# Features stationary and 512 mask rows moving in a seven-product adjacency kernel, with degrees counted from the masks

**Profiler page.** One profiled execution on the slowest core, in us unless ns is written; L12 is line 12 of the kernel. 1 busy time (PEld: TensorE's weight loads), 2 busy tenths in 40 slices (PEclk: granted clock), 3 DMA queues, 4 the chain that ended last, 5 costly groups with the idle time before them and its releaser, 6 DMA issues. The chain is left out here.

```text
span 908.4 us, 18518 instructions
## 1 busy us (share of the span) xinstructions
PE 894.4 (98%) x7726; PEld 755.3 (83%) x7726; DVE 638.1 (70%) x1238; ACT 379.6 (42%) x325; POOL 93.6 (10%) x122
## 2 busy tenths in 40 slices
PE   7999899999999999999999999999999999999997
PEld 5555488888888888888888888888888888888886
DVE  5999866777676666667776676666666677667763
ACT  3999853333333333333333333333333333333320
POOL 3888830000000000000000000000000000000000
PEclk9999999999999999999999999999999999999999
DMA  6586779999999999999999999999999999999940
GB/s 214 174 287 235 267 249 417 398 409 405 377 378 374 377 385 380 382 379 371 366 376 373 365 376 367 379 374 389 374 391 359 380 376 368 375 371 371 372 198 13
DMA packets 61506, 312.76 MB, mean 344 GB/s; under 512 B 6896, under 2 KB 8304, under 8 KB 28656
## 3 DMA queue, kind: packets, MB, share of 16 engines
q1 hardware_dynamic: 60880, 311.06, 87.9%
q10 hardware_dynamic: 544, 0.52, 0.2%
HBM read 294.78 MB, written 16.78 MB: 343 GB/s over the span
## 5 line engine op out<-in xcount | busy, mean ns | idle before, releaser
L635 PE MATMUL banks<-t,operands 128*128 128x257 f16 x7168 | 786.2, 272 | 0.1
L635 PEld LDWEIGHTS banks<-t,operands 128*128 128x128 fp8e4 x7168 | 695.3, 97 | 91.1 <-issue 0.3
L478 ACT ACTIVATE plain<-stage,few 128x2048 uint8<-128x2048 int32 x128 | 256.1, 2002 | 312.7 <-DMA stage<-in_adj_dram 311.4
L714 DVE TENSOR_SCALAR operands<-stage 128x2048 uint8<-128x2048 int32 x128 | 156.6, 1230 | 33.7 <-DMA stage<-in_adj_dram 33.6
L729 DVE TENSOR_TENSOR operands<-plain,operands 128x1024 uint32<-128x1024 uint32 x64 | 78.5, 1226 | 73.2 <-PE banks L635 67.3
L745 DVE TENSOR_TENSOR work<-banks,work 128x512 f32<-128x512 f32 x32 | 22.1, 692 | 134.2 <-ACT work L529 134.2
L577 PE MATMUL banks<-t,xh 128*128 128x512 f16 x384 | 87.6, 379 | 1.0 <-DVE xh L695 1.0
L732 DVE TENSOR_TENSOR operands<-plain,operands 128x1024 uint32<-128x1024 uint32 x64 | 78.2, 1222 | 0.0
L577 PEld LDWEIGHTS banks<-t,xh 128*128 128x128 f16 x384 | 37.5, 98 | 40.1 <-DVE xh L695 1.2
L529 ACT ACTIVATE work<-banks 128x516 f32<-128x516 f32 x32 | 19.2, 600 | 99.8 <-PE banks L635 99.8
L533 ACT ACTIVATE work<-banks 128x256 f32<-128x256 f32 x31 | 11.9, 383 | 82.1 <-PE banks L635 82.1
(11 more groups left out here) (78 smaller groups left out, 360.1 us busy)
## 6 DMA issues: line engine op xcount, KB each, us to landing
stage<-in_adj_dram SPq DMA_DIRECT2D x256, 1024.0 KB, 9.2
xh<-in_x_dram SPq DMA_DIRECT2D x32, 256.0 KB, 8.6
own<-out_dram SPq DMA_DIRECT2D x32, 256.0 KB, 10.0
out_dram<-xh SPq DMA_DIRECT2D x31, 256.0 KB, 5.7
t<-in_x_dram SPq DMA_DIRECT2D x30, 256.0 KB, 4.6
out_dram<-operands SPq DMA_DIRECT2D x22, 256.0 KB, 2.5
out_dram<-work SPq DMA_DIRECT2D x10, 256.0 KB, 2.2
plain<-in_x_dram SPq DMA_DIRECT2D x2, 256.0 KB, 5.4
```

The costliest lines, as they stand in the source:

```text
L478: act.activation(plain[:, i % 2, b - A12, :].bitcast(U8), stage[:, b, :], ACT.Sigmoid, bias=steep, scale=STEEP, saturate=False).then_inc(f ...
L635: mm = pe.matmul(banks[:, n, 0:width], bytes_of[:, k, :], t16[:, KQ * h + k, SLOT[n], 0:width], start=(h == 0 and k == 0), stop=(h == 1 an ...
L714: dve.tensor_scalar(operand(i, o).bitcast(U8), stage[:, b, :], 0.0, float(MINUS_ONE_BYTE), ALU.is_gt, ALU.mult).then_inc(formed_v, 1)
```

**Timings so far.**

- median of 3 runs: 909.55 us (909.51 to 910.0)
- the profiled execution's own time: 910.26 us
- its span: 908.4 us
- TensorE matmul busy: 894.4 us (98%)
- of these, the masks' matmuls (L635, 7168): 786.2 us, idle before them 0.1 us
- TensorE weight load busy: 755.3 us (83%)
- VectorE busy: 638.1 us (70%)
- ScalarE busy: 379.6 us (42%)
- GpSimd busy: 93.6 us (10%), all of it in the first 130 us
- DMA: 312.76 MB, mean 344 GB/s

**Task.**

```python
h = jnp.maximum(_layernorm(x, axis=-1), 0.0)
mask = (adj > 0).astype(x.dtype)
deg = jnp.sum(mask, axis=1, keepdims=True)
agg = mask @ h / jnp.maximum(deg, 1.0)
self_f = h @ W_self + b_self
nb_f = agg @ W_nb + b_nb
out = concatenate([self_f, nb_f], -1) @ W_comb + b_comb
x = x + relu(out)
```

**Patch.** A round now covers 512 row pairs, and there are 8 rounds of 8 parts of the sum (again 64 steps of four 1 MB blocks). z is the stationary operand, its high and its low half one after the other, and 512 columns of mask bytes move; the products come out with features on the partitions and rows along the columns. The degree no longer comes from a column of ones: VectorE masks the signs off two operands and adds the other two masks, GpSimd adds the bytes up over the 8 parts of a round, ScalarE casts the sum to float16, and TensorE sums it over the partitions into 8 partitions by 128. One round later VectorE inverts that, and two transfers write it out and spread it over all partitions. The stage holds six blocks in place of four, and the plain masks are kept once in place of twice. The own term, x and the output are laid out turned; the own term's projection is split into matmuls of 256 columns. The x and own-term loads and the stores of a round go out from ScalarE's queue, 1 MB each. The last two steps interleave their products.

The core of the diff:

```diff
-HALVES_OF_K = 2
-STEPS = PAIRS * HALVES_OF_K
+ROUNDS = 8
+PARTS = 8
+STEPS = ROUNDS * PARTS
+K_TILES = 4
+ROWS = 512
+BLOCKS_HELD = 6
...
             def product(r, part, n):
...
-                width = D + 1 if n in ONES_OF else D
-                bytes_of = operand(i, OPERAND[n]).bitcast(FP8).rearrange("p (k m) -> p k m", k=KQ)
-                for k in range(KQ):
-                    mm = pe.matmul(banks[:, n, 0:width], bytes_of[:, k, :], t16[:, KQ * h + k, SLOT[n], 0:width],
-                                   start=(h == 0 and k == 0), stop=(h == 1 and k == KQ - 1))
+                bytes_of = operand(i, OPERAND[n]).bitcast(FP8).rearrange("p (k m) -> p k m", k=K_TILES)
+                for k in range(K_TILES):
+                    for low in range(2):
+                        mm = pe.matmul(banks[:, n, :], t16[:, K_TILES * part + k, SLOT[n], low * P:(low + 1) * P],
+                                       bytes_of[:, k, :], start=(part == 0 and k == 0 and low == 0),
+                                       stop=(part == PARTS - 1 and k == K_TILES - 1 and low == 1))
                 mm.then_inc(product_done, 1)
+            def sum_total(r):
+                if r > 0:
+                    pe.wait_ge(deg_held, r)
+                pe.wait_ge(pick_set, 1)
+                pe.wait_ge(total_cast, r + 1)
+                for b in range(8):
+                    mm = pe.matmul(banks[0:8, DEGREES, 0:P], pick[:, b, :], total_16[:, b, :], start=(b == 0), stop=(b == 7))
+                mm.then_inc(summed, 1)
+            for s in range(STEPS - 2):
+                r, part = divmod(s, PARTS)
+                for at, n in enumerate(ORDER):
+                    product(r, part, n)
+                    if part == 0 and r > 0 and at == 1:
+                        sum_total(r - 1)
...
             def project(j):
...
                 for t in range(2):
-                    steps = [(half, i, w) for half in range(HALVES) for i, w in TERMS]
                     for at, (half, i, w) in enumerate(steps):
-                        mm = pe.matmul(pair_ps[j % RING][:, t, :].rearrange("p (a n) -> p a n", a=2), h_t[:, j % RING, i, t, half, :],
-                                       w12[:, w, half, :].rearrange("p (a n) -> p a n", a=3)[:, 0:2 + t:1 + t, :],
+                        pe.matmul(into[:, 1, t * D:(t + 1) * D], h_t[:, j % RING, i, t, half, :],
+                                  w12[:, w, half, (1 + t) * D:(2 + t) * D], start=(at == 0), stop=(at == len(steps) - 1))
+                for f in range(2):
+                    for at, (half, i, w) in enumerate(steps):
+                        mm = pe.matmul(into[:, 0, f * D:(f + 1) * D].rearrange("p (t m) -> p t m", t=2),
+                                       w12[:, w, half, W_OWN + f * P:W_OWN + (f + 1) * P], h_t[:, j % RING, i, :, half, :],
                                        start=(at == 0), stop=(at == len(steps) - 1))
...
+            def prepare(i):
+                dve.wait_ge(formed_v, 2 * (i + 1))
+                if i >= 1:
+                    dve.wait_ge(counted, i)
+                else:
+                    dve.wait_ge(h_turned, PAIRS)
+                dve.tensor_scalar(counts[:, :, :], operands[:, i % 2, PLACE_OF[O3]:PLACE_OF[O3] + 2, :], SIGN_OFF, None,
+                                  ALU.bitwise_and).then_inc(absolute, 1)
+                if i >= 2:
+                    dve.wait_ge(product_done, 7 * (i - 1))
+                if i == 0:
+                    dve.wait_ge(formed_p, 2)
+                else:
+                    dve.wait_ge(formed_s, 2 * i)
+                dve.tensor_tensor(operands[:, i % 2, 0:2, :], plain[:, :, :], twice(a11), ALU.bitwise_xor
+                                  ).then_inc(operand_ready, 1)
+                dve.tensor_tensor(operands[:, i % 2, 2:4, :], plain[:, :, :], twice(a22), ALU.bitwise_xor
+                                  ).then_inc(operand_ready, 1)
+                dve.wait_ge(absolute, i + 1)
+                dve.tensor_tensor(counts_2, counts_2, plain_2, ALU.add).then_inc(joined, 1)
+                dve.scalar_tensor_tensor(operand(i, O1), a22, SIGN_OFF, a11, ALU.bitwise_and, ALU.bitwise_xor
+                                         ).then_inc(operand_ready, 1)
...
+            for s in range(STEPS - 2):
+                r, part = divmod(s, PARTS)
+                base = {n: 7 * s + at + 1 for at, n in enumerate(ORDER)}
+                prepare(s + 1)
+                form(s + 2, A22)
+                form(s + 2, A11)
+                if part == PARTS - 1:
+                    take_outer(r, base)
+                    take_inner(r, base)
+                if part == 0 and r > 0:
+                    hold_degree(r - 1)
+                    invert(r - 1)
+                if part == 2 and r > 0:
+                    add_to_own(r - 1)
+                if part == 4 and r > 0:
+                    add_x(r - 1)
...
+            def add_up(i):
+                r, part = divmod(i, PARTS)
+                pool.wait_ge(joined, i + 1)
+                pool.tensor_tensor(counts_4[:, :, 0:2, :], counts_4[:, :, 0:2, :], counts_4[:, :, 2:4, :], ALU.add
+                                  ).then_inc(quartered, 1)
+                pool.wait_ge(quartered, i + 1)
+                if part == 0:
+                    if r > 0:
+                        pool.wait_ge(total_cast, r)
+                    pool.tensor_tensor(total_4, counts_4[:, :, 0, :], counts_4[:, :, 1, :], ALU.add).then_inc(counted, 1)
+                else:
+                    pool.tensor_tensor(counts_4[:, :, 0, :], counts_4[:, :, 0, :], counts_4[:, :, 1, :], ALU.add
+                                      ).then_inc(halved, 1)
+                    pool.wait_ge(halved, i - r)
+                    pool.tensor_tensor(total_4, total_4, counts_4[:, :, 0, :], ALU.add).then_inc(counted, 1)
...
+            def store_inverse(r):
+                act.wait_ge(inverted, r + 1)
+                act.wait_ge(own_loaded, (r + 1) * DONE)
+                act.dma_start(scratch(r), degree).then_inc(inverse_stored, DONE)
+            def load_rdeg(r):
+                act.wait_ge(inverse_stored, (r + 1) * DONE)
+                if r > 0:
+                    act.wait_ge(scaled, 2 * r)
...
+                act.dma_start(rdeg, out[r, 0:1, 0:2, :].to_broadcast([P, 2, ROWS])).then_inc(rdeg_loaded, DONE)
...
+            def load_again(r):
+                act.wait_ge(own_added, 2 * (r + 1))
+                act.dma_start(work, x_turned[r, :, :, :]).then_inc(x_again, DONE)
...
+            dve.wait_ge(product_done, LAST_BASE + 14)
+            dve.wait_ge(own_added, 2 * r + 3)
+            halves = slice(0, ROWS // 2), slice(ROWS // 2, ROWS)
+            for n, at in enumerate(halves):
+                dve.tensor_tensor(work[:, 2, at], banks[:, M7, at], rdeg[:, 0, at], ALU.mult).then_inc(m7_scaled, 1)
+            for n, at in enumerate(halves):
+                dve.wait_ge(m7_scaled, n + 1)
+                dve.tensor_tensor(own[:, 0, at], own[:, 0, at], work[:, 2, at], ALU.subtract).then_inc(own_added, 1)
+            for n, at in enumerate(halves):
+                dve.wait_ge(relued, 2 * r + 4 + n)
+                dve.tensor_tensor(x_end[:, 0, at], x_end[:, 0, at], own[:, 0, at], ALU.add).then_inc(x_added, 1)
```

More of the change, by code:

```diff
@@ L11 @@
 U8 = mybir.dt.uint8
+U16 = mybir.dt.uint16
 ALU = mybir.AluOpType
@@ L76, with place_of, loads_of @@
 A22, A11, A12, A21 = range(4)
[L79 to L83, removed]
+BLOCKS_HELD = 6
+LOADED = [(i, b) for i in range(3) for b in (A22, A11, A12, A21)] + [
+    (i, b) for i in range(3, STEPS) for b in (A12, A21, A22, A11)]
+TURN_OF = {block: n for n, block in enumerate(LOADED)}
+def place_of(i, b):
+    return TURN_OF[i, b] % BLOCKS_HELD
+def loads_of(i, b):
+    return TURN_OF[i, b] // BLOCKS_HELD + 1
+FORM_STEPS_V = {25: A22, 26: A11}
+PLAIN_STEPS_V = {27: A12, 28: A21}
+NEXT_STEPS_V = {29: A22, 30: A11}
+PREPARE_STEP = 31
 X_AHEAD = 14
 LOAD_STEPS = {10: A22, 11: A11, 13: A12, 15: A21}
-NEXT_LOADS = {20: (1, A22), 22: (1, A11), 23: (1, A12), 25: (1, A21), 27: (2, A22), 29: (2, A11)}
+NEXT_LOADS = {17: (1, A22), 19: (1, A11), 27: (1, A12), 28: (1, A21), 30: (2, A22), 31: (2, A11)}
+LAST_BASE = 7 * (STEPS - 2)
 TURNS_AFTER = {1: (2, 3), 2: (4,), 3: (5,), 4: (6, 7)}
@@ L118, in sem @@
             return ctx.enter_context(nc.semaphore(name))
[L121 to L128, removed]
+        t16 = sb("t16", [P, PAIRS, 7, D], F16)
@@ L129, in graph_layer @@
+        stage = sb("stage", [P, BLOCKS_HELD, SPAN], I32)
+        operands = sb("operands", [P, 2, 7, WORDS], U32)
+        plain = sb("plain", [P, 2, WORDS], U32)
+        counts = sb("counts", [P, 2, WORDS], U32)
+        arena = sb("arena", [P, 6 * D + 3 * KEPT], F32)
+        total = sb("total", [P, 2, ROWS // 4], U32)
+        pick = sb("pick", [P, 8, 8], F16)
         ident = sb("ident", [P, P], F32)
         few = sb("few", [P, 272], F32)
-        x_again = xh[:, 0:4 * D].rearrange("p (n d) -> p n d", n=2)
```

(179 more changed lines are left out.)

400 lines of the change are left out of this document (154 added, 246 removed).

**Predicted.** TensorE was taken to bound the kernel: 909.5 - 13 (matmuls) + 4 (degree sums) + 1 (split projections) + 1 (tail) = 902.5 us, 8 times in 10 between 895 and 922, if VectorE and GpSimd keep up.

**Outcome.** Faster: a run takes 0.74% less time than it did.

| | before | after |
|---|---|---|
| median | 909.77 us (4 runs, 909.51 to 910.09) | 902.87 us (4 runs, 902.23 to 904.73) |
| span of the profiled execution | 908.4 us | 900.2 us |
| TensorE matmul busy | 894.4 us, 7726 matmuls | 887.6 us, 4598 matmuls |
| the masks' matmuls | 786.2 us | 775.1 us |
| VectorE busy | 638.1 us | 741.8 us |

The ratio is 0.9926, 95% interval 0.9914 to 0.9938. The profiled execution after is also the fastest of its four runs (902.23 us).

What follows compares the result with a forecast made beforehand.

Steps and rivals of the forecast that it cites:

- the terms for it: Masks' stage on TensorE: 13 us saved by halving the matmuls, less 4 us added for the degree sums.
- TensorE sets the time where the change acts: Masks' stage, 300 to 400 us: TensorE busy throughout at full clock, 112 matmuls and 12.25 us a step.
- 3584 matmuls at the spacing of the 512-column projections, 773 us in place of 786: Masks' matmuls on TensorE: halved count, same columns, 215.8 ns each as in the early stage, 13 us saved.
- Degree sums on TensorE, 4 us: Added TensorE work: 64 matmuls of 128 columns to sum the degrees, some 4 us more.
- Projections split, 1 us: Projections on TensorE: each goes from 12 into 24 matmuls, some 1 us more in all.
- The tail, 1 us longer: After TensorE's end: VectorE, ScalarE, VectorE again and a 256 KB store, 1 us added to the earlier 4.75.
- The early stage as before, but for the projections: Before the masks: the sum changes nothing there except some 1 us more for the split projections.
- VectorE's step 9.0 us: VectorE in each step: forms, exclusive ors, product-one operand, mask, add and round's end take 9.0 us, within 12.1.
- The rival, a ring of 11.5 to 12.6 us: VectorE and GpSimd in each step: at 12.6 us, 64 steps end near 931 us; chance of slower 0.26.
- The transfers carry the same bytes: DMA transfers: the same bytes as before, in longer rows; no time added for them.

**Why the prediction was right, and where its terms were off.**

The predicted 902.5 us came out at 902.87 us. The main cause of the measured outcome is that the masks' stage, which TensorE fills from end to end, needs half as many matmuls, each with its weight load, for the same masks. Run as two 256-column matmuls each, with everything else of the change in place, they took the whole gain back: 910.45 us, against 902.87 us for the change and 909.77 us for the kernel before.

That the sum came so near is in part luck. In the profiled executions the stage gained 7.4 us where the terms for it made 9 (13 less 4), the tail cost 2.2 us where 1 was put, and the start came 3.0 us earlier where the split projections were to cost 1. The last miss, 4.0 us, covers the other two, 1.6 and 1.2, and its size varies from one execution to the next: between the medians the whole gain is 6.9 us, between the profiled spans 8.2.

- *TensorE sets the time where the change acts.* Right. The masks' matmuls have no idle time ahead of them before or after, and with GpSimd's adds cut to a few words, which frees VectorE for some 11 us of every 100, the time stays at 903.43 us and the masks' stage at 778.9.
- *3584 matmuls at the spacing of the 512-column projections, 773 us in place of 786.* The mechanism is right, the gain 1.2 us smaller: they are spaced 216.07 ns, so 774.4 us, -11.8 us in place of -13. The Trainium skill, "TensorE: Matmul & The Clock Gate", section "Back-to-back issue gap", gives the gap of a single matmul at full clock as N/2.4 + 2.5 ns, and some 131 ns per matmul of 512 columns in a sustained stream with weight loads. This long stream, each matmul with its weight load, agrees with the first and not with the second, and here the measurement decides: 216.07 ns is 2.7 ns over 512 columns at 2.4 GHz, and the 109.28 ns of the run with two matmuls each is 2.6 over 256.
- *What the -11.8 us consist of.* The prediction put it all on the spacing and said that the columns stay the same, but 4096 columns of ones, which counted the degree, are gone. The kernel before with almost all of these left out took 906.35 us against 910.08, and its masks' matmuls 3.3 us less. The other 8.5 us are the halved count; in the run with two 256-column matmuls each, the stage grew by 8.9 us.
- *Degree sums on TensorE, 4 us.* Right: 0.54 us in each of 8 rounds, 4.3 us.
- *Projections split, 1 us.* Right: the two halves of a pair's projection take 2.62 us in place of 2.59, 32 times.
- *The tail, 1 us longer.* Too small: 2.2 us. The work between the last product and its store takes 2.5 us in place of 1.06, and the store of 256 KB lands 2.9 us after its issue in place of 2.1 for 64 KB. Both were in the diff; the 1 us was not worked out from rows.
- *The early stage as before, but for the projections.* This is the step that failed. The masks' stage begins 3.0 us earlier in the profiled execution, although the projections cost 1 us more: the first projection is 1.2 us earlier, as no matmul of the weights waits for its transfer there, and between it and the masks TensorE stands some 2.8 us less. Part of this is chance, as the wait for a weight transfer also shows in a profile with the new code (0.58 us) and is shorter in a second one with the old (0.63 in place of 1.27): over four profiles of the new early code and two of the old the stage begins 2.0 us earlier on average. Which edit took the waits away stays open; no run changed one of these edits by itself. The gain more than made up for the two misses above, in the matmuls' spacing and in the tail.
- *VectorE's step 9.0 us.* Too small: 83.6 us of 100 are 10.1 us a step, as the form, which turns a loaded block into bytes, takes 1.85 us beside GpSimd in place of 1.23. It stayed off the path.
- *The rival, a ring of 11.5 to 12.6 us: mask, exclusive ors and add on VectorE, then three adds on GpSimd before the next mask.* It is there but shorter. The prices put on it add up to 11.2 and not to 11.5 us, and GpSimd's three adds take 4.8 us in the step read where 6.4 was put; no form holds them off. Behind the mask VectorE still waits for TensorE in 42 of 64 steps, 1.8 us on average and at most 2.74. With three more GpSimd adds in each step the ring did set the pace, at 12.5 us a step and 988.4 us in all.
- *The transfers carry the same bytes.* Not quite: 316.42 MB in place of 312.76, with eight new transfers of 512 KB that spread the inverse degrees over all partitions, and 23408 packets under 2 KB in place of 8304. No masks' matmul waited for a transfer.

The four runs of the changed kernel spread over 2.5 us, those before over 0.6. The stage began anywhere from 114.30 to 116.10 us in four profiles of the same early code, which would explain most of it; that too was only read from traces.

**What to carry to other kernels.**

Where TensorE is busy throughout, count its matmuls as well as its columns: 3584 fewer, each with its weight load, were worth 8.5 us of 786 here, 2.4 ns each, and swapping which operand moves is a way to fewer and wider ones. An instruction beside the path could take half as long again here (1.85 us in place of 1.23) at no cost, since the trace shows its engine waiting for the path; find the ring that it belongs to and compare the ring with the step. Sum the start and the end as carefully as the middle: here they moved by 3.0 and 2.2 us, against 7.4 us in the stage that the change was about.

**What the runs showed of the hardware.**

- A 257-column matmul costs 0.83 ns more than one of 256, two columns' time at 2.4 GHz and not one: 3968 of them cut to 256 columns made the masks' matmuls 3.3 us shorter.
- GpSimd and VectorE slow each other, and in both directions: VectorE's form, which has one input, takes 1.98 us beside a GpSimd add and 1.25 us where those adds have only a few words; a GpSimd add of 256 elements takes 1.58 us beside that form and 0.72 us with VectorE idle. VectorE's two exclusive ors kept 1.23 and 1.22 us; in the step read they run while GpSimd waits.
- Which operand is float16 and which is one byte wide made no difference that shows: 256-column masks' matmuls took 782.9/7168 = 109.2 ns with mask bytes stationary (128 of them with 257 columns) and 109.28 ns with mask bytes moving.
- In the run with three more GpSimd adds in each step, TensorE stood still for up to 4.5 us at the seven changes of round, and behind these stops its granted clock was 0.50 (1.2 GHz) for a while: 5 matmuls in 2 us, and 11 once the clock was full again.
